# A decoder layer with eight experts: reordered ranking of tokens, weight blocks loaded in pieces from an earlier signal

### What does this kernel compute?

```python
x = x + lru(layernorm(x))
x = x + xattn(layernorm(x), ctx)
xt = layernorm(x).reshape(T, D)
probs = softmax(xt @ Wg + bg)
gate_vals, exp_idx = top_k(probs, 2); gate_vals /= sum(gate_vals)
pos = rank of each (choice, token) within its expert; keep = pos < capacity
buf[eidx, pos] = xt                       # rows of each expert
h  = gelu(buf @ W1[e] + b1[e]);  ye = h @ W2[e] + b2[e]
out = x + sum over the 2 choices of gate * ye[eidx, pos]
```

### What was edited?

Blocks from the seventh on are loaded by four DMAs of a quarter of the columns each, 2 KB in each partition where it was 8 KB, and the semaphore count that ScalarE waits for is adapted. SyncE issues them from `got[1]` on, not `got[2]`. On GpSimd the low parts of the rows of batches 4 to 7 come after the last two rstd. On VectorE the scaling of batch 6 stands ahead of batch 7's evacuation, that of batch 7 behind the choice of experts, and the gate's two operations behind the one-hot rows of expert 0. On ScalarE the high part of batch 7's rows stands behind the exponential of the gate.

```diff
--- before.py
+++ after.py
@@ -310,13 +310,24 @@
             return slice(b * S, (b + 1) * S)
 
 
+        def pieces_of(u):
+
+            return 4 if u >= RAW + 2 else 1
+
+        def loaded(u):
+
+            return 16 * sum(pieces_of(v) for v in range(u % RAW, u + 1, RAW))
+
         def raw_load(eng, u):
             if u >= RAW:
 
                 eng.wait_ge(w_hi, u - RAW + 1)
                 eng.wait_ge(w_lo, u - RAW + 1)
             src = (w1 if u % 2 == 0 else w2)[u // 2]
-            eng.dma_start(raw[u % RAW][:, :], src).then_inc(ld_raw[u % RAW], 16)
+            n = KF * D // pieces_of(u)
+            for c in range(pieces_of(u)):
+                eng.dma_start(raw[u % RAW][:, c * n:(c + 1) * n],
+                              src[:, c * n:(c + 1) * n]).then_inc(ld_raw[u % RAW], 16)
 
         def split_of(u):
             hi, lo = ((w1_hi, w1_lo), (w2_hi, w2_lo))[u % 2]
@@ -370,7 +381,7 @@
                              xn_sb[:, bs, :]).then_inc(st_xn, 16)
             raw_load(sp, RAW + 1)
 
-            sp.wait_ge(got[2], 32)
+            sp.wait_ge(got[1], 32)
             for u in range(RAW + 2, 2 * E):
                 raw_load(sp, u)
             sp.wait_ge(st_out, 48)
@@ -457,12 +468,8 @@
                 rstd_of(2, b)
                 if b >= 2 and b < B - 2:
                     split_rows(b - 2)
-                if b == B - 3:
-                    split_low(B - 4)
-                if b == B - 2:
-                    split_low(B - 3)
-            split_low(B - 2)
-            split_low(B - 1)
+            for b in range(B - 4, B):
+                split_low(b)
 
 
             pool.wait_ge(gate0_ready, 1)
@@ -544,7 +551,7 @@
             def w_high(u, parts=1, part=0):
                 n = KF * D // parts
                 cols = slice(part * n, (part + 1) * n)
-                act.wait_ge(ld_raw[u % RAW], 16 * (u // RAW + 1))
+                act.wait_ge(ld_raw[u % RAW], loaded(u))
                 if u >= 4:
 
                     act.wait_ge(pe_hid if u % 2 == 0 else pe_y,
@@ -690,14 +697,14 @@
             act.activation(one_b[:, :], cst[0:S, C_ONE:C_ONE + S], ACT.Copy).then_inc(counts_ready, 1)
             turn3_evac(B - 1)
             rows_high(B - 2)
-            act.wait_ge(xn_ready, 2 * B)
-            rows_high(B - 1)
             act.activation(tokq[:, 0, :], cst[0:S, C_TOKH:C_TOKH + KB], ACT.Copy)
             act.activation(rows_h[:, :], cst[0:S, C_ROW:C_ROW + CAP], ACT.Copy)
             act.activation(tok_h[:, :], cst[0:S, C_TOK:C_TOK + B], ACT.Copy).then_inc(tok_h_ready, 1)
             act.activation(rows_b[:, :], cst[0:S, C_ROW:C_ROW + CAP], ACT.Copy).then_inc(rows_b_ready, 1)
             act.wait_ge(dlog_ready, 1)
             act.activation(e2[:, :], dlog[:, :], ACT.Exp).then_inc(e2_ready, 1)
+            act.wait_ge(xn_ready, 2 * B)
+            rows_high(B - 1)
             load_table(4, ACT.Gelu_apprx_tanh)
             def xe_high(e):
                 act.wait_ge(pe_xeT, e + 1)
@@ -1289,6 +1296,7 @@
                 dve.wait_ge(pe_logits, b + 1)
                 c = KD * S
                 if b == B - 1:
+                    dve.wait_ge(rstd_ready, 3 * B)
                     link(dve.scalar_tensor_tensor(lgu[:, :], wsum[:, :], mv[:, b, 0:1], bank[2 + b % 2][0:S, c:c + E],
                                                   ALU.mult, ALU.add))
                     dve.scalar_tensor_tensor(lg[:, b, :], lgu[:, :], rstd[:, b:b + 1], bg_sb[:, :],
@@ -1358,13 +1366,12 @@
                     best(b - 4)
             logits_out(B - 4)
             best(B - 4)
+            ln_scale(2, B - 2)
             x3_evac(B - 1)
-            ln_scale(2, B - 2)
             logits_out(B - 3)
             best(B - 3)
             dve.wait_ge(pe_wsum, 1)
             link(dve.tensor_scalar(wsum[:, :], bank[6][0:S, 0:E], -1.0, None, ALU.mult))
-            ln_scale(2, B - 1)
 
             dve.wait_ge(ld_cst, 16)
             logits_out(B - 2)
@@ -1389,9 +1396,7 @@
             dve.tensor_tensor(hot[:, :, :], chosen[:, :].unsqueeze(1).to_broadcast([S, E, KB]),
                               cst[0:S, C_EXP:C_EXP + E * KB].rearrange("p (e k) -> p e k", e=E),
                               ALU.is_equal).then_inc(hot_ready, 1)
-            dve.wait_ge(e2_ready, 1)
-            link(dve.tensor_scalar(den[:, :], e2[:, :], 1.0, None, ALU.add))
-            dve.reciprocal(gate[:, 0:B], den[:, :]).then_inc(gate0_ready, 1)
+            ln_scale(2, B - 1)
 
             def rows_of(e0, e1):
                 ks = slice(e0 * KB, e1 * KB)
@@ -1411,6 +1416,10 @@
             for b in range(B):
                 dve.tensor_scalar(hot0[0:S, b, :], cst[0:S, C_ROW:C_ROW + CAP], row0[:, 0, b:b + 1], None,
                                   ALU.is_equal).then_inc(hot0_ready, 1)
+
+            dve.wait_ge(e2_ready, 1)
+            link(dve.tensor_scalar(den[:, :], e2[:, :], 1.0, None, ALU.add))
+            dve.reciprocal(gate[:, 0:B], den[:, :]).then_inc(gate0_ready, 1)
 
             dve.wait_ge(tok_h_ready, 1)
             for b in range(B):
```

### Where does the old version spend its time?

One profiled execution on the slowest core, in us unless ns is written; L12 is line 12 of the kernel. 1 busy time (PEld: TensorE's weight loads), 2 busy tenths in 40 slices (PEclk: granted clock), 3 DMA queues, 4 the chain that ended last, 5 costly groups with the idle time before them and its releaser, 6 DMA issues.

```text
span 199.7 us, 3995 instructions
## 1 busy us (share of the span) xinstructions
PE 181.1 (91%) x1498; PEld 169.4 (85%) x1498; DVE 144.2 (72%) x301; ACT 118.9 (60%) x223; POOL 97.3 (49%) x111
## 2 busy tenths in 40 slices
PE   8699999979899999978999999899999999999910
PEld 8489898967578788867999999899999999999900
DVE  0778958988558688789799976898795959673200
ACT  2566987403666645352387876997977959592000
POOL 1584204663202465662357888813982835332360
PEclk9969999999999999999999999999999999999995
DMA  5999999769700523066010259999696734040422
GB/s 147 306 403 421 267 188 194 143 197 345 309 0 0 210 54 113 2 150 227 3 49 25 53 185 368 347 361 373 130 345 163 217 42 51 5 50 3 49 25 25
DMA packets 9534, 32.67 MB, mean 164 GB/s; under 512 B 1572, under 2 KB 5556, under 8 KB 7098
## 3 DMA queue, kind: packets, MB, share of 16 engines
q1 hardware_dynamic: 6224, 28.56, 44.4%
q0 software_dynamic: 2976, 3.69, 11.3%
q10 hardware_dynamic: 315, 0.17, 0.4%
HBM read 28.56 MB, written 3.85 MB: 162 GB/s over the span
## 4 chain that ended last, share of the span: by engine, by line
PE 74%; DVE 8%; issue 4%; POOL 4%; DMA 4%; ACT 3%; POOLq 0%; DVEq 0%
PE bank L771 15%; PE bank L773 15%; PE bank L772 15%; PE bank L953 4%; PE bank L962 4%; PE bank L931 4%; DMA out_dram<-y_sb,put_idx 2%; DMA x_all<-in_x_dram 2%; PE bank L1039 2%; DVE xh L1255 2%; PE bank L1070 2%; PE bank L764 1%; POOL w_lo L440 1%; PE bank L921 1%; PE bank L791 1%
## 5 line engine op out<-in xcount | busy, mean ns | idle before, releaser
L495 POOL DMA_INDIRECT out_dram<-y_sb,put_idx x16 | 29.6, 1850 | 33.1 <-DMA out_dram<-y_sb,put_idx 17.3
L1160 DVE TENSOR_TENSOR w_lo<-raw,w_hi 128x2048 fp32r<-128x2048 f32 (+1 forms) x22 | 37.0, 1701 | 7.9 <-ACT w_hi L552 7.9
L552 ACT ACTIVATE w_hi<-raw 128x2048 fp32r<-128x2048 f32 (+1 forms) x25 | 31.7, 1293 | 11.2 <-PE bank L773 8.5
L771 PE MATMUL bank<-xeT_hi,w_hi 128*128 128x240 f32 x128 | 35.8, 280 | 0.8 <-issue 0.8
L773 PE MATMUL bank<-xeT_hi,w_lo 128*128 128x240 f32 x128 | 35.2, 275 | 0.0
L772 PE MATMUL bank<-xeT_lo,w_hi 128*128 128x240 f32 x128 | 35.2, 275 | 0.0
L771 PE MATMUL bank<-w_hi,hid_hi 128*120 128x256 f32 x120 | 33.7, 281 | 0.0
L773 PE MATMUL bank<-w_hi,hid_lo 128*120 128x256 f32 x120 | 33.6, 280 | 0.0
L772 PE MATMUL bank<-w_lo,hid_hi 128*120 128x256 f32 x120 | 33.6, 280 | 0.0
L714 ACT ACTIVATE hid<-bank,vec 128x240 f32<-128x240 f32 x64 | 24.8, 460 | 3.9 <-PE bank L773 3.6
L771 PEld LDWEIGHTS bank<-xeT_hi,w_hi 128*128 128x128 f32 x128 | 24.2, 189 | 1.2 <-issue 1.2
(11 more groups left out here) (212 smaller groups left out, 413.1 us busy)
## 6 DMA issues: line engine op xcount, KB each, us to landing
raw<-in_w_dram SPq DMA_DIRECT2D x16, 1024.0 KB, 7.1
yT<-in_y_turned_dram SPq DMA_DIRECT2D x1, 2896.0 KB, 19.6
yr<-in_y_rows_dram SPq DMA_DIRECT2D x1, 2200.7 KB
b_sb<-in_b_dram SPq DMA_DIRECT2D x1, 960.0 KB
wa<-in_w_att_dram SPq DMA_DIRECT2D x1, 899.0 KB, 10.0
out_dram<-x_all SPq DMA_DIRECT2D x2, 400.0 KB
xn_dram<-xn_all SPq DMA_DIRECT2D x2, 400.0 KB
wl<-in_w_lru_dram SPq DMA_DIRECT2D x3, 256.0 KB, 7.6
```

The lines of the kernel that those rows point to most:

```text
L495: pool.indirect_dma_start(out, bass.IndirectOffsetOnAxis(ap=put_idx[:, h:h + 1], axis=0), y_sb[:, e % 2, j, :], None, bounds_check=OUT_ROW ...
L552: ins = act.activation(split_of(u)[0][:, cols], raw[u % RAW][:, cols], ACT.Copy)
L771: pe.matmul(dst, a[0], b[0], start=first, stop=False, **kw)
L1160: ins = dve.tensor_tensor(lo[:, cols], raw[u % RAW][:, cols], hi[:, cols].bitcast(F32), ALU.subtract)
```

### What were the times without the change?

| | before |
|---|---|
| median of 3 runs | 206.77 us |
| the three runs | 201.18, 207.34, 206.77 us |
| profiled execution, its own time | 201.51 us |
| span of the profiled execution | 199.7 us |
| TensorE matmul busy | 181.1 us, 91% |
| VectorE, ScalarE, GpSimd busy | 144.2, 118.9, 97.3 us |
| granted TensorE clock, mean | 0.981 |
| chain that ended last | PE 74%, DVE 8%, issue 4%, POOL 4%, DMA 4%, ACT 3% |

### What was expected?

TensorE was taken to bound the kernel from expert 0's first matmul, a VectorE, GpSimd and TensorE ranking chain before. Fastest run 201.18, less 0.3, less 0.7, plus 0.3: 200.5 us, range 199.3 to 206.8.

### Faster or slower?

Run time went up by 2.5%.

| | before | after |
|---|---|---|
| median of 10 runs | 206.64 us | 206.86 us |
| lowest to highest | 199.94 to 207.66 us | 204.34 to 210.95 us |
| ratio of undisturbed runs | | 1.0252, 95% interval 1.0192 to 1.0312 |
| profiled execution, its own time | 201.51 us | 206.59 us |
| span of the profiled execution | 199.7 us | 204.8 us |

The two medians are near each other only because some executions, six of the ten of before among them, are some 6 us longer at a lower mean clock; the ratios leave such runs out, the profiles before and after are without it, and those of whole blocks, of the reordering alone and of the release put back have it, with TensorE at half its clock from about 90 to 104 us.

A forecast was written before the change was run, and what follows sets the result against it.

The forecast's parts named there:

- The reordering gains 0.3 us: Token ranking before expert 0: scaling batches 6 and 7 moves into VectorE's waits; 0.3 us gained.
- The seventh weight block, released earlier, comes sooner and so removes a gap of 0.76 us on TensorE: 0.7 us: Ahead of expert 3's products: block issued 4 to 5 us earlier, TensorE's 0.76 us gap goes; 0.7 us gained.
- Loads beside the gather cost 0.3 us, since pieces of 2 KB let its 1 KB rows through sooner: Expert 3's second gather: two or three 1 MB loads run against it, 1.3 us slack; 0.3 us allowed as price.
- The other side: slower, some 207.5 us, if the loads hold the gather back by 6 us or more and TensorE stalls some 5 us: Turn of expert 3's rows: gather held back 6 us or more, some 5 us stall, about 207.5 us or more; chance 0.07.

### Why was the prediction wrong?

The prediction was 200.5 us, with a range to 206.8: a gain of 0.7 us on the fastest run before. The median was 206.86, and the ratio to the kernel before 1.0252, a loss. The cause, in one sentence: with the release moved to expert 2's rows three 1 MB blocks are issued early, and beside them the second of the two gathers (indirect DMAs from DRAM) that bring expert 3's rows lands 9.3 us after its issue in place of 4.1, so that TensorE stands idle for 4.0 us, after which it runs 2.6 us longer at half its clock. Holding back only the blocks behind the seventh, in the changed kernel, brought the ratio from 1.0252 to 0.9947; that shows these blocks to be the cause. That the profiled execution, 206.59 us, still lies in the range is luck: the upper end was taken from the spread of three runs before, and no stall stood in it.

- *The reordering gains 0.3 us.* In the two profiles the step holds: the first product of expert 0's rows starts 0.46 us earlier. With the reordering alone the kernel took 0.9989 of the time before, with 1 inside the interval, so in the timing it is not shown.
- *The seventh weight block, released earlier, comes sooner and so removes a gap of 0.76 us on TensorE: 0.7 us.* In the profile of the changed kernel this mechanism did not work, though the gap is gone: the block was issued 5.4 us earlier, but two more blocks followed it at once and ScalarE, the first to use it, could start on it only 0.23 us earlier than before, at 121.09 for 121.32; the gap closed because TensorE came 5.2 us later. (With the same loads and the filling matmuls named below ScalarE did not wait for the block and started on it at 118.13, so its landing varies.) With only this block early it did work: ScalarE did not wait for the block, there was no gap, and the kernel took 0.9947 (0.9913 to 0.9981) of the time before. With the reordering alone the gap was 0.13 us in the profile, so 0.76 us is the size in one profile and not a fixed price.
- *Loads beside the gather cost 0.3 us, since pieces of 2 KB let its 1 KB rows through sooner.* This step failed. The conflict was seen, and its slack: before, the gathered rows landed 1.3 us ahead of their use. But the price of 0.3 us had no row behind it; the wait was 3.96 us. Whole blocks with the same early release took 1.0243, pieces 1.0252: the size of the pieces did nothing that the runs can show. Counted by bytes, the gather's packets started about 5 us after its issue, where they had started after 2.5, and took 2.5 us, where they had taken 1. The Trainium skill, "DMA: Bandwidth & Descriptors", section "Queues, rings and completion order", says that an engine takes turns between its queue rows, a whole packet of several descriptors at a time. In this trace the gathers' queue moves nothing from 114.5 to 117 us while the loads' queue moves 0.55 MB, and then both move; whether rows of the gather were already waiting in its queue in that stretch, and how long one turn is, no run here shows.
- *The sum held no term for TensorE's clock.* This step was missing. After the 4.0 us of idle time the granted clock was 0.50 (1.2 GHz) and the work behind the wait took 5.76 us in place of 3.12. With TensorE kept busy by filling matmuls through the same wait the clock stayed at full and the kernel took 1.0094 of the time before in place of 1.0252. The stretch itself, 3.75 us of filling there, was paid in both.
- *The other side: slower, some 207.5 us, if the loads hold the gather back by 6 us or more and TensorE stalls some 5 us.* This was the mechanism that came true, with a chance of only 0.07. Its condition was set too high: the gather was held back 5.2 us, and the kernel was slower all the same. Its time does not follow from the prediction's own terms: 201.18 less 0.3 less 0.7 plus 5 is 205.2, not 207.5. The slowest gather beside loads in the trace before, 10.0 us, was the row from which to price the 0.3 as well: 10.0 less 4.1 less the slack of 1.3 gives 4.6 us of stall.

The parts do not add up. With the release put back and the pieces kept, the kernel still took 1.0101 (1.0041 to 1.0161), on three of thirteen runs: in its profile the seventh block, late and in pieces, was used 6.8 us after its first issue, a whole one 5.3, and TensorE stood 3.25 us ahead of expert 3's products and ran at 0.53 of its clock behind that. In the changed kernel this price does not show, since TensorE comes late to these products anyway. Of the 1.5 us between 6.8 and 5.3, the fourth issue begins 1.3 us after the first (122.26 and 120.96); how much of the difference that makes was not taken apart.

### What carries over to other kernels?

When a wait that holds back bulk loads is moved earlier, list every small transfer that TensorE needs next, its landing time beside loads in the same trace, and its slack; price the change from the slowest landing beside loads (10.0 us before, 9.3 in the changed kernel), not from the one alone (4.1). Count how many blocks the new signal frees at once: the kernel with one block early was 0.5% faster than before, the one with three early 2.5% slower, and in its profile even the first of the three could be used only 0.23 us sooner. Add to a stall of some microseconds on TensorE the time that the lower clock behind it costs, here two thirds of the stall again.

### What did the runs show of the hardware?

- Blocks cut into four DMAs of 256 KB with 2 KB runs move more slowly than whole ones with 8 KB runs. In stretches of 2 us where the loads alone fill the DMA engines, whole blocks in the kernel before (118.5 to 120.5 us) moved at 422 GB/s, and pieces in the kernel with only the seventh block early (120 to 122 us) at 341:

```profile
DMA packets 105, 0.84 MB, mean 422 GB/s; under 512 B 2, under 2 KB 2, under 8 KB 2
```

```profile
DMA packets 375, 0.68 MB, mean 341 GB/s; under 512 B 42, under 2 KB 42, under 8 KB 375
```

  The Trainium skill, "DMA: Bandwidth & Descriptors", section "Measured (HBM→SBUF, 128 partitions, SWDGE, issued from GpSimd)", advises to batch transfers to 1 MiB or more; it measured loads issued by GpSimd, these are issued by SyncE, and they agree in direction. The size of a DMA and the length of its runs changed together here, so which of them slows the loads is not shown.
- A wait of 1.17 us on TensorE left the granted clock at 1.00; one of 3.96 us was followed by 0.50 until about 127 us, and one of 3.25 us, with the release put back, by 0.53.
- In the changed kernel one DMA issue on SyncE took up to 2.53 us, where the median is 0.43; in the kernel before the longest was 0.45 and the median 0.33.
